# Output bias of the attention projection: two rank-one matmuls per half become one broadcast load and a VectorE add

## The chip, the cores and the metric

The kernel runs on one core of one Trainium2 chip. A core has five engines that each follow their own instruction stream and meet on semaphores: TensorE (PE in the profile; PEld is its weight load), VectorE (DVE), ScalarE (ACT), GpSimd (POOL) and SyncE (SP), which issues the DMAs. The metric is the time of one execution in microseconds of device time, as a median over several runs.

## The reference

One sandwich-normed transformer block in fp32, with B=4 sequences of S=1024 tokens, width D=256, 16 heads of 16 and a hidden width of 1024:

```python
q, k, v = (heads(layernorm(x) @ W.T) for W in (Wq, Wk, Wv))
attn = softmax(causal(q @ k.T / sqrt(16))) @ v
a = attn @ Wo.T + bo
x = x + layernorm(a)
g = layernorm(x)
h = fwht(silu(g @ W1.T) * (g @ W3.T))
x = x + layernorm(h @ W2.T)
```

Neither layernorm has a gain or an offset of its own. `bo` is a vector of 256 numbers, the same for every token. It is added before a layernorm, so it can't be left out.

## The kernel before, in words

All matmuls of the projections keep fp32 accuracy by splitting each operand into a high and a low part (tiles `..._hi`, `..._lo`) and adding three products: hi·hi, hi·lo and lo·hi. The helper `split_products` (L602 is its matmul) does that over two chunks of 128 of the contraction, so six matmuls for one output of 128x256.

The work is cut in two ways. Attention goes by 16 **turns** t=0 to 15, each four heads of one sequence. Everything that is done by tokens (layernorm, projections, feed-forward) goes by 16 **quarters** of 256 tokens. The program is written out, on every engine, as 22 bodies, t=-1 to 20, of 12 steps with two places each; (5,1) below is step 5, place 1. The body of turn t scores, exponentiates and weighs the values of turn t (L694 the scores, L878 the exponential, L735 the values), takes the row maxima of turn t+1 (L717 and the mask L704 on TensorE, reduced by VectorE in L1045), makes q, k and v of quarter t+5 (up to t=10), the output projection of quarter c=t-4 (t=4 to 19), and the feed-forward of quarter f=t-5. Bodies t=16 to 20, called the **tail** here, have no attention left.

What goes where inside a body is fixed by tables. FULL holds for t=4 to 10, LATE for 11 to 15, TAIL for 16 to 20. Each table gives a use of TensorE by step and place; the output projection, called `attn` there, stands at (5,0) in FULL and LATE and at (0,0) in TAIL. Each engine walks the same tables in program order, so an instruction that waits holds up all that stands behind it on its engine. TensorE writes into a ring of seven PSUM banks (`Rp` in the profile); before it reuses a bank, it waits for the semaphore of that bank's reader (`wait_for_banks`).

One `attn` tile is two halves of 128 tokens, each 128x256 in one bank. For each half, TensorE does the six matmuls of `split_products` and then two more (L657): a 128x128 tile of ones, `ones`, against `bo_hi` and `bo_lo`, tiles of 128x256 that hold the two parts of the bias in their first row and zero elsewhere. That adds `bo` to all 128 rows. The second half raises `c_attn`. Then:

- ScalarE copies the bank to SBUF as `an` (L839, through the helper `copy`, so L807 in the profile; `an` is a slice of the tile `work`) and raises `c_raw`.
- VectorE takes the layernorm statistics of `an` (L961, L966, L969), GpSimd makes 1/deviation (`rs`, L1160), VectorE makes the shift (`nmr`, L991), ScalarE normalises (L863), GpSimd adds `x`, and a second layernorm leads to the transposes (L663) for the feed-forward.

Which engine reads a bank, and what it does, stands in that engine's `x_reader` (ScalarE L809 on, VectorE L1011 on). VectorE calls its `x_reader` one place after TensorE's use and ahead of the reduction of the row maxima of that place. In the opening, SyncE loads inputs one after the other; L564 loads `bo` as one row into the tile `On` and three other inputs with it, under the semaphore `rest_in`. VectorE sets `ones`, `bo_hi` and `bo_lo` with memsets (L1127, L1129), and in body t=-1 ScalarE casts the row to `bo_hi` and VectorE subtracts to get `bo_lo` (L956, through `minus_hi`).

Of the kernel before, what the change touches and what calls it, by code (L numbers as in the profile page):

```python
# [27 lines left out]
P = 128  # L28
# [202 lines left out]
def block(nc, x, wqT, wkT, wvT, woT, bo, w1T, w3T, w2T, had, ident, upper, out):  # L231
    ctx = ExitStack()
    with ctx:
# [23 lines left out]
        wo = [sb(f"wo_{n}", [P, KC, D], F32R) for n in ("hi", "lo")]  # L257
        bo_r = [sb(f"bo_{n}", [P, D], F32R) for n in ("hi", "lo")]
        ones = sb("ones", [P, P], F32R)
        w13 = [sb(f"w13_{n}", [P, 2, KC, H], F32R) for n in ("hi", "lo")]  # L260
# [37 lines left out]

        hadF, upF, bo_row = On[:, 0, 0:P], On[:, 0, P:2 * P], On[0:1, 1, 0:D]
        raw_wo = raw[:, 1536:2048].rearrange("p (k n) -> p k n", k=KC)  # L300
# [110 lines left out]
        def _(sp):  # L411
# [150 lines left out]
            for dst, src in ((hadF, had), (upF, upper), (raw_wo, woT.rearrange("(k p) n -> p k n", p=P)),  # L562
                             (bo_row, bo.rearrange("(o n) -> o n", o=1))):
                sp.dma_start(dst, src).then_inc(rest_in, 16)  # L564
# [31 lines left out]
        def _(pe):  # L596
# [22 lines left out]
            def x_part(kind, j, i, n):  # L619
# [31 lines left out]
                elif kind == "attn":  # L651
                    if i == 0:
                        pe.wait_ge(c_ohi, c + 1)
                        pe.wait_ge(c_olo, c + 1)
                    split_products(half, oT, wo, slice(i * P, (i + 1) * P), slice(0, D), KC, stop=False)
                    for n in range(2):
                        mm = nc.tensor.matmul(half, ones[:], bo_r[n][:], start=False, stop=(n == 1))  # L657
                    done = c_attn
                elif kind == "ln2T":
                    if i == 0:  # L660
                        pe.wait_ge(c_xn2, c + 1)
                    for k in range(2):
                        mm = nc.tensor.transpose(half[:, k * P:(k + 1) * P], xn2[:, k, i * P:(i + 1) * P], identF[:])  # L663
                    done = c_T
                elif kind == "ffn":
                    if j == 0 and i == 0:
                        pe.wait_ge(c_hi, f + 1)
                        pe.wait_ge(c_lo, after(c_lo, f + 1))
                    mm = split_products(half, [w13[h][:, i] for h in range(2)], nT, slice(j * P, (j + 1) * P),
                                        slice(0, QT), KC)  # L670
                    done = f_gu
                elif kind == "down":
                    if i == 1:
                        return
                    for k in range(NF):
                        if j == 0:
                            pe.wait_ge(f_lo, after(f_lo, 8 * f + k + 1))
                        for m, (lh, rh) in enumerate(((0, 0), (0, 1), (1, 0))):
                            mm = nc.tensor.matmul(half, hh[lh][:, k, j * P:(j + 1) * P], w2[rh][:, k, :],  # L679
                                                  start=(k == 0 and m == 0), stop=(k == NF - 1 and m == 2))  # L680
                    mm.then_inc(f_down, 1)
                    return
# [107 lines left out]
            def bodies(t, *rest):  # L790
                if t == 4:
                    pe.wait_ge(w2_set, 1)
                    pe.wait_ge(lo_set, 5)
                    pe.wait_ge(w13_set, 3)
# [10 lines left out]
        def _(act):  # L805
# [3 lines left out]
            def x_reader(kind, j, n, reused=True):  # L809
# [22 lines left out]
                elif kind == "maxT":  # L832
                    act.wait_ge(m_T, after(m_T, 2 * u + j + 1))
                    act.wait_ge(mrow_in[j], after(mrow_in[j], 64 * u))
                    copy(mrow[:, j, :], whole[0:32, 0:P]).then_inc(m_row, 1)
                elif kind == "attn":
                    act.wait_ge(c_attn, after(c_attn, c + 1))
                    act.wait_ge(c_x1, after(c_x1, c))
                    copy(an, halves).then_inc(c_raw, 1)  # L839
                elif kind == "ln2T":  # L840
# [45 lines left out]
            def late_weights():  # L886
                act.wait_ge(rest_in, 64)
                act.wait_ge(small_set, 1)
                copy(bo_r[0][0:1, :], bo_row).then_inc(hi_set, 1)
                copy(wo[0][:], raw_wo).then_inc(hi_set, 1)  # L890
# [63 lines left out]
        def _(dve):  # L954
# [56 lines left out]
            def x_reader(kind, j, n):  # L1011
# [6 lines left out]
                elif kind == "qk":  # L1018
                    dve.wait_ge(a_qkhi, after(a_qkhi, 2 * a + j + 1))
                    hi, lo = front_qk(a, j)  # L1020
                    minus_hi(lo, halves, hi).then_inc(a_qklo, 1)
                elif kind == "ln2T":
                    dve.wait_ge(c_hi, c + 1)
# [36 lines left out]
            def split(n):  # L1060
                dst, src, hi = ((wqk[1][:, :, 0:D], raw_q, wqk[0][:, :, 0:D]), (wqk[1][:, :, D:2 * D], raw_k, wqk[0][:, :, D:2 * D]),
                                (wv[1][:], raw_v, wv[0][:]), (bo_r[1][0:1, :], bo_row, bo_r[0][0:1, :]),
                                (wo[1][:], raw_wo, wo[0][:]))[n]
# [3 lines left out]
            def body(t, par, second, maxima, front, wo_stage, ffn_stage):  # L1067
# [4 lines left out]
                for s in range(NS):  # L1072
                    if (t, s) == (-1, 4):
                        split(3)
                        split(4)
                    m = (2 * s, 2 * s + 1) if maxima else ()
# [49 lines left out]
            nc.vector.memset(mhalf[:], -0.5)  # L1126
            nc.vector.memset(ones[:].bitcast(F32), 1.0)  # L1127
            for n in range(2):
                nc.vector.memset(bo_r[n][:].bitcast(F32), 0.0)  # L1129
            nc.vector.memset(spare[:], 0.0).then_inc(small_set, 1)  # L1130
# [158 lines left out]
```

## Time and profile before

| what | value |
| --- | --- |
| runs | 931.10, 932.66, 934.44 us; median 932.66 |
| the profiled execution's own time | 931.87 us |
| its span in the profile | 929.90 us |
| mean granted TensorE clock | 0.986 |
| DMA | 88.20 MB, mean 95 GB/s |

The profile and all its rows are of the one execution of 931.87 us, which is 1.97 us longer than its span. Busy times are sums over an engine's instructions; an engine can be busy without anybody waiting for it, so the page's chain of work (which goes back from the last instruction, always to what released it) tells more of the end than the busy shares do. Matmuls overlap their neighbours: the duration of one in a list is longer than the step from one to the next.

### The profile page before, as it was taken

What the parts mean: (1) busy time and instruction counts of PE and PEld (TensorE: products, weight loads), DVE (VectorE), ACT (ScalarE), POOL (GpSimd) and SP (SyncE); (2) the same over time, 40 slices, a digit from 0 to 9 for tenths busy, and PEclk for the clock granted to TensorE, in tenths of its full rate; (3) what the DMA queues carried; (4) which work ended last, traced back from release to release, by engine and by line L of the source; (5) the groups of instructions that cost most, each with busy time, mean ns of one, the idle gap of its engine ahead of it and who ended that gap; (6) DMA issues with size and microseconds to landing.
All of it is one profiled execution on the core that took longest, in us unless ns stands there. A gap on an engine that the chain in (4) does not pass through costs nothing.

```text
span 929.9 us, 18845 instructions
## 1 busy us (share of the span) xinstructions
PE 868.5 (93%) x6928; PEld 587.5 (63%) x6928; DVE 641.6 (69%) x1306; ACT 524.1 (56%) x909; POOL 317.9 (34%) x533
## 2 busy tenths in 40 slices
PE   4988899899999999999999999999999999998996
PEld 4745445344476676667666676657565656688996
DVE  6767876868876777767677776776777684366553
ACT  3334665665656565656557565656566575744443
POOL 1217422322332323234242323333333434344444
PEclk9988999999999999999999999999999999999998
DMA  4656264243423232322324232122121212121100
GB/s 144 206 174 230 63 217 142 76 135 101 131 79 121 82 126 82 110 77 63 121 86 133 71 109 85 56 67 73 55 75 55 86 55 70 44 64 48 47 13 23
DMA packets 79308, 88.20 MB, mean 95 GB/s; under 512 B 12785, under 2 KB 61554, under 8 KB 79218
## 3 DMA queue, kind: packets, MB, share of 16 engines
q1 hardware_dynamic: 79218, 87.00, 29.7%
q8 instruction: 56, 0.92, 0.4%
q14 instruction: 34, 0.28, 0.1%
HBM read 48.43 MB, written 38.01 MB: 93 GB/s over the span
## 4 chain that ended last, share of the span: by engine, by line
PE 66%; DVE 13%; ACT 10%; issue 5%; POOL 3%; DMA 2%; SPq 1%; POOLq 0%; DVEq 0%; ACTq 0%
PE Rp L602 23%; PE Vp L735 12%; PE Rp L717 10%; PE Rp L679 8%; PE Rp L694 8%; DVE m L1045 6%; ACT Pt L878 6%; PE Rp L704 4%; ACT work L863 1%; DVE st L961 1%; POOL hh_lo L1188 1%; DVE work L1033 1%; DVE hw L1030 1%; POOL rs L1160 1%; DVE work L973 1%
## 5 line engine op out<-in xcount | busy, mean ns | idle before, releaser
L1045 DVE TENSOR_REDUCE m<-Rp 128x2 f32<-128x1024 f32 (+3 forms) x344 | 338.8, 1000 | 89.7 <-PE Rp L694 59.9
L878 ACT ACTIVATE Pt<-Rp 128x1024 f32<-128x1024 f32 (+2 forms) x352 | 292.0, 838 | 99.8 <-PE Rp L717 94.8
L717 PE MATMUL Rp<-Qs,Ks 50*128 50x512 f32 (+3 forms) x768 | 167.0, 439 | 6.2 <-DVE m L1045 3.2
L735 PE MATMUL Vp<-Pt,Vg 128*32 128x512 f32 (+3 forms) x1536 | 167.6, 501 | 3.0 <-POOL Pt L1176 2.5
L694 PE MATMUL Rp<-Ks,Qs 48*128 48x512 f32 (+3 forms) x768 | 146.4, 377 | 22.5 <-DVE m L1045 9.7
L717 PEld LDWEIGHTS Rp<-Qs,Ks 50*128 50x128 f32 x768 | 71.2, 185 | 146.0 <-issue 83.1
L1188 POOL TENSOR_TENSOR hh_lo<-work,hh_hi 128x256 fp32r<-128x256 f32 x128 | 93.3, 738 | 87.2 <-ACT hh_hi L807 87.0
L1030 DVE SCALAR_TENSOR_TENSOR hw<-work,Rp 128x256 f32<-128x256 f32 x128 | 53.7, 420 | 90.7 <-ACT work L848 79.6
L1173 POOL TENSOR_TENSOR spare_p<-spare_p 1x1 f32<-1x1 f32 x128 | 23.7, 185 | 258.3 <-ACT Pt L878 233.7
L602 PE MATMUL Rp<-nT_hi,w_hi 128*128 128x256 f32 x512 | 108.8, 294 | 0.0
L694 PEld LDWEIGHTS Rp<-Ks,Qs 48*128 48x128 f32 x768 | 75.1, 188 | 49.7 <-ACT Pt L878 22.3
L602 PE MATMUL Rp<-nT_lo,w_hi 128*128 128x256 f32 x512 | 101.2, 279 | 0.0
L602 PE MATMUL Rp<-nT_hi,w_lo 128*128 128x256 f32 x512 | 100.6, 278 | 0.0
L1160 POOL TENSOR_TENSOR rs<-ve,mhalf 128x2 f32<-128x2 f32 x64 | 44.5, 695 | 157.7 <-DVE ve L969 157.6
L848 ACT ACTIVATE work<-Rp 128x256 f32<-128x256 f32 x128 | 48.4, 378 | 69.0 <-PE Rp L602 69.0
L1176 POOL TENSOR_SCALAR_AFFINE_SELECT Pt<-Pt 128x512 f32<-128x512 f32 x128 | 80.4, 628 | 0.0
L602 PEld LDWEIGHTS Rp<-nT_hi,w_hi 128*128 128x128 f32 x512 | 77.7, 190 | 1.8 <-issue 1.2
L679 PE MATMUL Rp<-w_hi,hh_hi 128*128 128x256 f32 x256 | 74.7, 292 | 3.9 <-POOL hh_lo L1188 3.9
L602 PEld LDWEIGHTS Rp<-nT_hi,w_lo 128*128 128x128 f32 x512 | 78.0, 188 | 0.0
L602 PEld LDWEIGHTS Rp<-nT_lo,w_hi 128*128 128x128 f32 x512 | 77.9, 188 | 0.0
L807 ACT ACTIVATE work<-Rp 128x256 f32<-128x256 f32 (+2 forms) x50 | 23.9, 477 | 88.3 <-PE Rp L679 71.1
L704 PE MATMUL Rp<-maskB,identB 128*128 128x128 bf16 x512 | 73.6, 226 | 0.0
(117 smaller groups left out, 1296.9 us busy)
## 6 DMA issues: line engine op xcount, KB each, us to landing
Qs<-qk_scratch SPq DMA_DIRECT2D x136, 96.0 KB, 2.2
Ks<-qk_scratch SPq DMA_DIRECT2D x136, 96.0 KB, 2.2
o_scratch<-On SPq DMA_DIRECT2D x32, 256.0 KB, 2.4
qk_scratch<-qk_hi SPq DMA_DIRECT2D x28, 256.0 KB, 3.2
qk_scratch<-qk_hi SPq DMA_DIRECT2D x12, 512.0 KB, 2.8
qk_scratch<-qk_lo SPq DMA_DIRECT2D x24, 256.0 KB, 3.2
work<-in_x SPq DMA_DIRECT2D x21, 256.0 KB, 2.9
work<-o_scratch SPq DMA_DIRECT2D x32, 128.0 KB
```

What stands on the lines that cost most here:

```text
L602: mm = nc.tensor.matmul(dst, left[lh][:, k, lcols], right[rh][:, k, rcols], start=(n == 0), stop=stop and n == 3 * k_chunks - 1)
L679: mm = nc.tensor.matmul(half, hh[lh][:, k, j * P:(j + 1) * P], w2[rh][:, k, :], start=(k == 0 and m == 0), stop=(k == NF - 1 and m == 2))
L694: mm = nc.tensor.matmul(max_banks(k, t)[:, half, :], Qs[par][lo:lo + 48, p, i * P:(i + 1) * P], Ks[par][lo:lo + 48, p, k0:k0 + w], start=T ...
L704: nc.tensor.matmul(max_banks(k, t)[:, half, w - P:w], identB[:], maskB[:], start=False, stop=True).then_inc(m_full, 1)
L717: mm = nc.tensor.matmul(pair("score", 2 * s + p, t)[:, half, at:at + n], Ks[par][lo:lo + 50, pp, kb * P:(kb + 1) * P], Qs[par][lo:lo + 50, ...
L735: mm = nc.tensor.matmul(Vp[32 * h:32 * h + 32, CH - n:CH], Vg[par][:, kb, h, :], Pt[:, s % 2, h, 0:n], start=(kb == 0), stop=(kb == 4 * c ...
L878: nc.scalar.activation(Pt[:, s % 2, 2 * p:2 * p + 2, 0:n], pair("score", 2 * s + p, t)[:, :, 0:n], ACT.Exp, scale=SCALE).then_inc(exp_done, 1)
L1030: nc.vector.scalar_tensor_tensor(hw[:, j % 2, :], th[:, j % 2, :], 1.0, whole[:, 0:QT], ALU.add, ALU.mult)\
L1045: nc.vector.tensor_reduce(dst[:, 2 * p:2 * p + 2], pair("max", k, t)[:, :, 0:w], AX.X, ALU.max, negate=True)\
L1160: nc.gpsimd.tensor_tensor(rs[:, n, :], ve[:, n, :], mhalf[:], ALU.pow).then_inc(s_rs, 1)
L1176: nc.gpsimd.affine_select(out=v, in_=v, compare_op=ALU.is_ge, fill=0.0, base=0, pattern=[[0, HG], [1, P]], channel_multiplier=-1).then_inc ...
L1188: nc.gpsimd.tensor_tensor(hh[1][:, j, :], hf[:, j % 2, :], hh[0][:, j, :].bitcast(F32), ALU.subtract)\
```

## The change

The bias is loaded once, broadcast over all 128 partitions, into a tile `bias` of 128x256. VectorE reads the projection's bank, adds `bias` and writes `an`, with the semaphores that ScalarE's copy had. The two bias matmuls of each half, ScalarE's copy, the tiles `ones`, `bo_hi` and `bo_lo` and what filled them are gone. `lo_set` counts one step less, as one split fewer is made. Nothing else differs; the ring of banks is as before.

```diff
--- before.py
+++ after.py
@@ -255,8 +255,7 @@
         wqk = [sb(f"wqk_{n}", [P, KC, 2 * D], F32R) for n in ("hi", "lo")]
         wv = [sb(f"wv_{n}", [P, KC, D], F32R) for n in ("hi", "lo")]
         wo = [sb(f"wo_{n}", [P, KC, D], F32R) for n in ("hi", "lo")]
-        bo_r = [sb(f"bo_{n}", [P, D], F32R) for n in ("hi", "lo")]
-        ones = sb("ones", [P, P], F32R)
+        bias = sb("bias", [P, D])
         w13 = [sb(f"w13_{n}", [P, 2, KC, H], F32R) for n in ("hi", "lo")]
         w2 = [sb(f"w2_{n}", [P, NF, D], F32R) for n in ("hi", "lo")]
 
@@ -296,7 +295,7 @@
         flat = work[:].rearrange("p a q -> p (a q)")
         raw_q, raw_k, raw_v = (raw[:, i * 512:(i + 1) * 512].rearrange("p (k n) -> p k n", k=KC) for i in range(3))
 
-        hadF, upF, bo_row = On[:, 0, 0:P], On[:, 0, P:2 * P], On[0:1, 1, 0:D]
+        hadF, upF = On[:, 0, 0:P], On[:, 0, P:2 * P]
         raw_wo = raw[:, 1536:2048].rearrange("p (k n) -> p k n", k=KC)
         raw_w2 = raw[:, 2048:4096].rearrange("p (c n) -> p c n", c=NF)
         had_a = flat[:, 0:2048].rearrange("p (c n) -> p c n", c=NF)
@@ -560,7 +559,7 @@
             for a in range(2, 5):
                 load_early(a)
             for dst, src in ((hadF, had), (upF, upper), (raw_wo, woT.rearrange("(k p) n -> p k n", p=P)),
-                             (bo_row, bo.rearrange("(o n) -> o n", o=1))):
+                             (bias[:], bo.rearrange("(o n) -> o n", o=1).to_broadcast([P, D]))):
                 sp.dma_start(dst, src).then_inc(rest_in, 16)
             store_front(0, 0)
             store_front(1, 0)
@@ -652,9 +651,7 @@
                     if i == 0:
                         pe.wait_ge(c_ohi, c + 1)
                         pe.wait_ge(c_olo, c + 1)
-                    split_products(half, oT, wo, slice(i * P, (i + 1) * P), slice(0, D), KC, stop=False)
-                    for n in range(2):
-                        mm = nc.tensor.matmul(half, ones[:], bo_r[n][:], start=False, stop=(n == 1))
+                    mm = split_products(half, oT, wo, slice(i * P, (i + 1) * P), slice(0, D), KC)
                     done = c_attn
                 elif kind == "ln2T":
                     if i == 0:
@@ -790,7 +787,7 @@
             def bodies(t, *rest):
                 if t == 4:
                     pe.wait_ge(w2_set, 1)
-                    pe.wait_ge(lo_set, 5)
+                    pe.wait_ge(lo_set, 4)
                     pe.wait_ge(w13_set, 3)
                 if t == 5:
                     pe.wait_ge(w13_set, 4)
@@ -833,10 +830,6 @@
                     act.wait_ge(m_T, after(m_T, 2 * u + j + 1))
                     act.wait_ge(mrow_in[j], after(mrow_in[j], 64 * u))
                     copy(mrow[:, j, :], whole[0:32, 0:P]).then_inc(m_row, 1)
-                elif kind == "attn":
-                    act.wait_ge(c_attn, after(c_attn, c + 1))
-                    act.wait_ge(c_x1, after(c_x1, c))
-                    copy(an, halves).then_inc(c_raw, 1)
                 elif kind == "ln2T":
                     act.wait_ge(c_T, after(c_T, c + 1))
                     act.wait_ge(f_gu, after(f_gu, 8 * c))
@@ -886,7 +879,6 @@
             def late_weights():
                 act.wait_ge(rest_in, 64)
                 act.wait_ge(small_set, 1)
-                copy(bo_r[0][0:1, :], bo_row).then_inc(hi_set, 1)
                 copy(wo[0][:], raw_wo).then_inc(hi_set, 1)
 
             def hadamard_out():
@@ -1019,6 +1011,11 @@
                     dve.wait_ge(a_qkhi, after(a_qkhi, 2 * a + j + 1))
                     hi, lo = front_qk(a, j)
                     minus_hi(lo, halves, hi).then_inc(a_qklo, 1)
+                elif kind == "attn":
+                    dve.wait_ge(c_attn, after(c_attn, c + 1))
+                    dve.wait_ge(c_x1, after(c_x1, c))
+                    nc.vector.tensor_tensor(an, halves, bias[:].rearrange("p (o d) -> p o d", o=1).to_broadcast([P, 2, D]), ALU.add)\
+                      .then_inc(c_raw, 1)
                 elif kind == "ln2T":
                     dve.wait_ge(c_hi, c + 1)
                     minus_hi(nT[1][:].rearrange("p k t -> p (k t)"), whole, nT[0][:].rearrange("p k t -> p (k t)"))\
@@ -1059,7 +1056,7 @@
 
             def split(n):
                 dst, src, hi = ((wqk[1][:, :, 0:D], raw_q, wqk[0][:, :, 0:D]), (wqk[1][:, :, D:2 * D], raw_k, wqk[0][:, :, D:2 * D]),
-                                (wv[1][:], raw_v, wv[0][:]), (bo_r[1][0:1, :], bo_row, bo_r[0][0:1, :]),
+                                (wv[1][:], raw_v, wv[0][:]),
                                 (wo[1][:], raw_wo, wo[0][:]))[n]
                 dve.wait_ge(hi_set, n + 1)
                 minus_hi(dst, src, hi).then_inc(lo_set, 1)
@@ -1072,7 +1069,6 @@
                 for s in range(NS):
                     if (t, s) == (-1, 4):
                         split(3)
-                        split(4)
                     m = (2 * s, 2 * s + 1) if maxima else ()
                     for place in range(2):
                         if t in (0, 1) and (s, place) == (7, 0):
@@ -1124,9 +1120,6 @@
                     shift(3, f_rs, f + 1, f_nmr)
 
             nc.vector.memset(mhalf[:], -0.5)
-            nc.vector.memset(ones[:].bitcast(F32), 1.0)
-            for n in range(2):
-                nc.vector.memset(bo_r[n][:].bitcast(F32), 0.0)
             nc.vector.memset(spare[:], 0.0).then_inc(small_set, 1)
             for rows in (slice(32, 64), slice(96, 128)):
                 nc.vector.memset(Ks[0][rows, :, :].bitcast(F32), 1.0).then_inc(ones_set[0], 1)
```

The line numbers of the changed kernel are a little lower from there on: VectorE's reduction is L1042, `minus_hi` L948, statistics L953, the shift L983, ScalarE's `copy` L804 and exponential L871; the new add is L1017.

VectorE in body t=13 (LATE; FULL has the same pieces around it), from step 4 to the statistics of `an`. `m0`, `m1` are row maxima, `work` holds `an` and other slices, `st6` layernorm statistics. Before:

```order
L956 TENSOR_TENSOR oT_lo<-work,oT_hi 128x512 [waits c_ohi]
L1030 SCALAR_TENSOR_TENSOR hw<-work,Rp 128x256 [waits f_lo,f_th]
L1033 TENSOR_TENSOR work<-hw,Rp 128x256 [waits f_w]
L1045 TENSOR_REDUCE m1<-Rp 128x2 [waits m_full]
L1045 TENSOR_REDUCE m0<-Rp 128x2 [waits m_full]
L961 BN_STATS st6<-work 128x6 [waits c_raw]
L961 BN_STATS st6<-work 128x6
```

With the change:

```order
L948 TENSOR_TENSOR oT_lo<-work,oT_hi 128x512 [waits c_ohi]
L1027 SCALAR_TENSOR_TENSOR hw<-work,Rp 128x256 [waits f_lo,f_th]
L1030 TENSOR_TENSOR work<-hw,Rp 128x256 [waits f_w]
L1042 TENSOR_REDUCE m1<-Rp 128x2 [waits m_full]
L1017 TENSOR_TENSOR work<-Rp,bias 128x512 [waits c_x1,c_attn]
L1042 TENSOR_REDUCE m0<-Rp 128x2 [waits m_full]
L953 BN_STATS st6<-work 128x6 [waits c_raw]
L953 BN_STATS st6<-work 128x6
```

One instruction is new: the add, between two reductions of row maxima. It waits for `c_attn` and `c_x1`, and the reductions and the statistics stand behind it.

ScalarE in the same body, around the copy of the projection. Before:

```order
L878 ACTIVATE Pt<-Rp 128x1024 [waits pv_done,s_full]
L807 ACTIVATE On<-Vp 128x512 [waits o_out0,pv_done]
L807 ACTIVATE work<-Rp 128x512 [waits c_x1,c_attn]
L807 ACTIVATE hh_hi<-work 128x256 [waits f_h]
L878 ACTIVATE Pt<-Rp 128x1024 [waits s_full]
L807 ACTIVATE mrow<-Rp 32x128 [waits mrow_in0,m_T]
```

With the change:

```order
L871 ACTIVATE Pt<-Rp 128x1024 [waits pv_done,s_full]
L804 ACTIVATE On<-Vp 128x512 [waits o_out0,pv_done]
L804 ACTIVATE hh_hi<-work 128x256 [waits f_h]
L871 ACTIVATE Pt<-Rp 128x1024 [waits s_full]
L804 ACTIVATE mrow<-Rp 32x128 [waits mrow_in0,m_T]
```

The copy, with its waits, is gone; the other instructions keep their order.

VectorE in the tail, body t=17, at places (0,0) to (1,0): `st6`, `mv` and `nmr` first of the feed-forward's layernorm (`f_...`), then of the projection's (`c_...`). Before:

```order
L966 BN_AGGR mv<-st6 128x2 x2
L969 TENSOR_SCALAR ve<-mv 128x2 [waits f_mv]
L991 SCALAR_TENSOR_TENSOR nmr<-mv,rs 128x2 [waits f_rs]
L961 BN_STATS st6<-work 128x6 [waits c_raw]
L961 BN_STATS st6<-work 128x6
```

With the change:

```order
L958 BN_AGGR mv<-st6 128x2 x2
L961 TENSOR_SCALAR ve<-mv 128x2 [waits f_mv]
L1017 TENSOR_TENSOR work<-Rp,bias 128x512 [waits c_x1,c_attn]
L983 SCALAR_TENSOR_TENSOR nmr<-mv,rs 128x2 [waits f_rs]
L953 BN_STATS st6<-work 128x6 [waits c_raw]
L953 BN_STATS st6<-work 128x6
```

Here the add stands ahead of the shift `nmr` of the other layernorm, so that one now also comes after `c_attn`. In the opening (not shown) VectorE loses three memsets and one subtraction, ScalarE one cast, and SyncE's load of `bo` keeps its position and writes 128x256 in place of 1x256. TensorE loses the four L657 of each tile and moves nothing.

## Rows read from the trace of the kernel before

**Rows 1.** The page: busy time, share of the span and count, by engine.

```profile
PE 868.5 (93%) x6928; PEld 587.5 (63%) x6928; DVE 641.6 (69%) x1306; ACT 524.1 (56%) x909; POOL 317.9 (34%) x533
```

**Rows 2.** The page: shares of the chain that ended last, by engine.

```profile
PE 66%; DVE 13%; ACT 10%; issue 5%; POOL 3%; DMA 2%; SPq 1%; POOLq 0%; DVEq 0%; ACTq 0%
```

**Rows 3.** Engines by stretch, for a FULL body (t=7) and a LATE one.

```profile
core 0: us, PE busy (x) PEld busy (x) DVE busy (x) ACT busy (x) POOL busy (x), PEclk, DMA share, GB/s
357.00:411.00 54.00, 53.21 (x437) 36.15 (x435) 39.12 (x83) 32.40 (x59) 17.71 (x31) 1.00 0.30 95
675.00:725.00 50.00, 48.26 (x394) 31.38 (x392) 35.88 (x72) 29.92 (x54) 17.18 (x31) 1.00 0.22 66
```

**Rows 4.** A bias matmul, group by form (count | busy, mean ns | idle).

```profile
L657 PE MATMUL Rp<-bo_hi,ones 128*128 128x256 f32 x32 | 9.3, 290 | 0.0
```

**Rows 5.** The chain in body t=13: start us, us, what.

```profile
698.49 0.24 PE Rp L657 x2
...
699.44 0.23 PE Rp L657 x2
699.67 0.42 PE Rp L717
700.10 0.29 PE Rp L694 x2
...
700.41 1.24 DVE m L1045
...
701.67 0.50 PE Rp L717 x2
```

**Rows 6.** The timeline of that place, VectorE and ScalarE [idle before, releaser].

```profile
699.71 0.60 ACT L807 ACTIVATE work<-Rp 128x512 f32<-128x512 f32 x1 [0.82 <-PE Rp L657]
...
700.41 1.23 DVE L1045 TENSOR_REDUCE m<-Rp 128x2 f32<-128x1024 f32 x1 [1.51 <-PE Rp L694]
```

**Rows 7.** Line 956, VectorE subtractions: duration ns min/median/max, first and last start.

```profile
L956 DVE TENSOR_TENSOR qk_lo<-Rp,qk_hi x28: 681/691/693, 16.2 to 547.3; 128x512 fp32r<-128x512 f32 x28
```

**Rows 8.** Line 1005, a VectorE product of two SBUF tiles, same columns.

```profile
L1005 DVE TENSOR_TENSOR work<-work,oT_hi x16: 680/687/1293, 227.2 to 880.9; 128x512 f32<-128x512 f32 x16
```

**Rows 9.** ScalarE's copy of the projection, group by form.

```profile
L807 ACT ACTIVATE work<-Rp 128x512 f32<-128x512 f32 x16 | 9.6, 598 | 16.2 <-PE Rp L657 16.2
```

**Rows 10.** The chain in body t=16, the first of the tail.

```profile
820.15 0.43 PE Rp L657 x2
...
821.86 0.43 PE Rp L657 x2
```

**Rows 11.** Engines by stretch around that tile (columns as in rows 3).

```profile
814.50:818.50 4.00, 2.82 (x33) 1.21 (x32) 3.25 (x10) 2.04 (x5) 1.45 (x3) 1.00 0.00 0
818.50:822.50 4.00, 3.72 (x22) 3.67 (x19) 0.22 (x1) 1.75 (x4) 1.27 (x1) 0.59 0.19 68
```

**Rows 12.** The timeline of body t=17: statistics, copy, shift, later transpose.

```profile
843.09 0.17 DVE L969 TENSOR_SCALAR ve<-mv 128x2 f32<-128x2 f32 x1
...
843.49 0.60 ACT L807 ACTIVATE work<-Rp 128x512 f32<-128x512 f32 x1 [1.51 <-PE Rp L657]
...
844.07 0.16 DVE L991 SCALAR_TENSOR_TENSOR nmr<-mv,rs 128x2 f32<-128x2 f32 x1 [0.81 <-POOL rs L1160]
...
854.90 0.63 PE L663 MATMUL Rp<-identF,work 128*128 128x128 f32 x4 [0.54 <-DVE work L973]
```

**Rows 13.** The timeline of the opening: bias load, weights, `rest_in` consumer, qk.

```profile
9.27 0.37 SPq L564 DMA_DIRECT2D On<-in_bo  x1
...
10.63 0.63 ACT L807 ACTIVATE wv_hi<-Pt 128x512 fp32r<-128x512 f32 x1 [0.69 <-DMA Pt<-in_wvT]
...
30.09 0.22 DVE L1149 CAST identB<-identF 128x128 bf16<-128x128 f32 x1
...
50.16 0.69 DVE L956 TENSOR_TENSOR qk_lo<-Rp,qk_hi 128x512 fp32r<-128x512 f32 x1 [3.61 <-ACT qk_hi L807]
```

**Rows 14.** The page: DMA issues (count, KB each, median us to landing).

```profile
o_scratch<-On SPq DMA_DIRECT2D x32, 256.0 KB, 2.4
```

## The prediction, made before the changed kernel ran

> **What bounds the kernel now.** I read the page's busy shares first: TensorE is busy 93% of the span, VectorE 69%, ScalarE 56% [rows 1]. A sum over the whole span can hide stages with other limits, so the shares of the chain come next: TensorE holds 66% of it, VectorE 13%, ScalarE 10% [rows 2]. Then the bodies: in one FULL body TensorE is busy 53.21 of 54.00 us at a full granted clock, VectorE 39.12; in a LATE stretch 48.26 and 35.88 of 50.00 [rows 3]. So from t=4 to 15, where twelve of the sixteen projection tiles lie, TensorE sets the pace, and what its stream loses there should shorten the span, if no wait takes its place.
>
> That the bias matmuls are on the path is not settled by the busy share, so I looked for them in the chain of waits. In body t=13 they stand in it as two pairs, one per half: 0.24 at 698.49 and 0.23 at 699.44, followed by the maxima's matmuls (L717) and scores (L694), a VectorE reduction of 1.24 and again L717 [rows 5]. The reader sees two things: the tile's price on the path is 0.24 + 0.23 = 0.47 us, not four times the 290 ns of a single one [rows 4], since matmuls overlap; and right behind it TensorE waits for VectorE, which is the engine that gets the new work.
>
> **Removed on TensorE, t=4 to 15.** The chain goes through the pairs in all twelve bodies, at 0.47 each: 12 × 0.47 = 5.64 us.
>
> **Added on VectorE, t=4 to 14.** The trace has no add of this kind. The nearest row is a VectorE operation of the same shape that reads one PSUM and one SBUF operand: 691 ns, never more than 693 [rows 7]. The lower bound is ScalarE's copy, which moved the same tile alone in 598 [rows 9]; the upper is VectorE's product of two SBUF tiles, mostly 687 but once 1293 [rows 8]. I take 0.69, as the add's sources are those of rows 7. Does it fit? ScalarE saw the tile finished at 699.71 and VectorE began its next reduction at 700.41, after 1.51 of idleness [rows 6]. With the matmuls gone both move 0.47 earlier: the add can start at 699.24 and end at 699.93; the reduction's own matmuls let it start at 699.94. It fits with 0.01 to spare. The eleven bodies with a reduction there have between 0.01 and 0.02, so the cover is exact, not ample: what the add takes above 0.70 comes on the path, once per body, because TensorE waits for that reduction. If it takes 1.29, each body loses 0.60. In t=15 no reduction follows. The wait for `c_attn` itself blocks nothing else: behind it stands that reduction, and behind that the statistics of `an`, which need the add anyway. `an` is written about 0.47 - 0.09 earlier than before, the 0.09 being 691 - 598 ns.
>
> The Trainium skill (Perfetto Trace Analysis, section Optimizing Scalar/DVE Operations) gives VectorE some 125 ns of access overhead on PSUM and ScalarE some 51 ns, and advises to move work from a saturated VectorE to ScalarE, which is this change backwards. The trace agrees on the order of prices, 691 against 598 ns; whether VectorE is saturated at this place is the second rival below.
>
> **ScalarE** loses sixteen copies, 9.6 us busy [rows 9]. In these bodies it waits for TensorE at that place (0.82 of idleness ahead of the copy [rows 6]), so I count nothing.
>
> **The tail, t=16.** The pairs stand on the chain with 0.43 each [rows 10], about twice as long, because the granted clock of that stretch is 0.59 of full speed (a mix of the chip's levels of 1.2 and 2.4 GHz), after a stretch in which TensorE was busy only 2.82 of 4.00 us [rows 11]. Removing 0.86 us of slow matmuls would bring 0.86 if the clock rose at the same point of the work. If it rises at the same moment instead, less work lies ahead of it at the low clock but none of the slow time is saved, and about half is given back, 0.43. I take 0.45, near the low end, since nothing here tells which, and keep 0.43 to 0.86.
>
> **The tail, t=17 to 19.** The pairs are not on the chain there. In t=17 the path goes through the feed-forward's statistics `ve` (until 843.26), GpSimd, the shift at 844.07 after 0.81 of idleness, and then the statistics of `an`; ScalarE had seen `c_attn` at 843.49 [rows 12]. The add can therefore run from 843.26 (`c_attn` now comes at 843.02) to 843.95, inside that idleness. I count nothing. With 1.29 it would end at 844.55 and delay the shift by 0.48 in each of three bodies; if the pairs' 0.47 counts after all, 1.41 more is won. Those are the bounds.
>
> **The opening.** SyncE's load of `bo` keeps its place at 9.27 and grows to 128 KB; twice as much lands within 2.4 us elsewhere [rows 14], and the first consumer of `rest_in` comes at 30.09 [rows 13]. Nothing. The memsets stand ahead of VectorE's first wait, while ScalarE still waits for the weights until 10.63; the subtraction stands ahead of 3.61 of idleness [rows 13]. Nothing again, in either direction.
>
> **Sum:** 5.64 + 0.45 + 0 + 0 = 6.09. Against the profiled execution of 931.87 that is 925.78; the median of the runs lies 0.79 higher, so 932.66 - 6.09 = 926.57, called **926.5**. The most that the bounds allow is 5.64 + 0.86 + 1.41 = 7.91, or 924.75, and the runs went to 1.56 below their median: 923.2, called 923.0. About 0.3%, or 2.8 us, is what a measurement of this kernel can tell from no change: faster ends at 929.86, slower begins at 935.46.
>
> **Rivals.**
> *The add is dearer than its nearest row* (1.29, as in the worst of rows 8). It is on the path where the reduction follows: for it, the exact cover [rows 6]; against it, 28 subtractions of the same kind between 681 and 693. GpSimd work that might stretch it was seen beside that one product; I give it to the four LATE bodies with a reduction, t=11 to 14, and three of the tail: 4 × 0.60 + 3 × 0.48 = 3.8 lost, 2.3 of 6.1 left, **930.4**. Chance 0.05.
>
> *VectorE is the bound at the place of the add.* Then the removed 0.47 was only time in which TensorE would have waited anyway, and 0.69 of new work comes on the path in twelve bodies: 12 × 0.69 - 0.45 = 7.8 more, **940.5**. It decides from n bodies with 0.69 n = 0.47 (12 - n) + 0.45, n = 5.3; slower beyond 0.3% from 8 of 12. For it: the chain passes to VectorE 0.7 us behind the tile [rows 5]. Against: VectorE stood idle 1.51 until that reduction and its releaser is TensorE [rows 6]. Chance 0.06.
>
> *The clock of the tail.* In t=17 TensorE waits 0.54 ahead of the transposes [rows 12]; with 0.47 less work it waits about 1.0, and if a stretch like that of t=16 follows, 4.00 us at 0.59 cost 4.00 × 0.41 = 1.64 [rows 11]. In three bodies: 4.9 of the 6.1 given back, **931.5**. For it: t=16's fall came after idleness. Against: none of t=17 to 19 shows it now. Chance 0.05. The Trainium skill (Perfetto Trace Analysis, section Matmul Optimizations) says that the matmul engine scales its power with utilization, so that matmuls should follow back to back; by that rule removing matmuls from a waiting engine could cost clock, as in this rival, and rows 11 agree in kind.
>
> *The gain is given back at the next wait*, each time: the chain has 10% of ScalarE and 2% of DMA [rows 2], and a body whose maxima or exponentials come at their own pace takes nothing from shorter TensorE work. Then about 0.4 remains of t=16, **932.2**. Against: 53.21 of 54.00 busy [rows 3]. Chance 0.04.
>
> **How the numbers follow.** The forecast has the remaining 0.80. Faster: its 0.80 and 0.01 of the first rival's spread, 0.81. Slower: 0.06. Same: the rest, 0.13. The range goes from 923.0 to 930.0: it holds the forecast with its bounds and the runs' scatter, and leaves the four rivals, 0.20, just outside or at its edge.
>
> **What would show it.** Right: L657 gone from the chain; the add near 691 ns, starting as the projection's last matmul ends; the reduction behind it starting within 0.1 of its matmuls' end; FULL bodies shorter by 0.47; no new stretch of low clock in the tail. Wrong: a chain that passes through the add into the reduction in most bodies (second rival), an add above 0.8 (first), a granted clock below 1 after t=17 (third), or bodies of unchanged length with longer waits of TensorE (fourth).

## The result, and the profile after

Measured together, with five runs each, the medians are 926.70 us with the change (925.24 to 926.97) and 934.44 before; the ratio is 0.9915 with a 95% interval from 0.9896 to 0.9933. Predicted were 926.5 and a gain of 6.1; the change is faster, by 6.3 to 9.7 us on that interval, under one per cent of the whole. The profiled execution took 925.24, with a span of 923.11, which is 6.75 below the span of before.

The busy times and the chain's shares on the page of the changed kernel answer to [rows 1] and [rows 2]:

```profile
PE 859.3 (93%) x6864; PEld 578.6 (63%) x6864; DVE 654.4 (71%) x1318; ACT 515.5 (56%) x892; POOL 318.3 (34%) x533
...
PE 67%; DVE 13%; ACT 10%; issue 5%; POOL 3%; DMA 2%; SPq 1%; POOLq 0%; DVEq 0%; ACTq 0%
```

They show the exchange, 64 matmuls and 16 copies for 16 adds (and the few instructions of the opening that are gone), and hardly anything of where time went. For that I cut each span into stages, at the start of the first matmul of each projection tile (the first L602 of a tile with `wo`, from the timeline; L601 and so on in the changed kernels). All times are in us; the kernels from "repeat" on are the experiments below.

| kernel profiled | start of t=4 | t=4 to 10 | t=11 to 15 | t=16 | t=17 to the end | span |
| --- | --- | --- | --- | --- | --- | --- |
| before | 232.70 | 365.20 | 220.96 | 22.54 | 88.46 | 929.86 |
| changed | 232.65 | 361.77 | 218.26 | 20.29 | 90.14 | 923.11 |
| changed, repeat | 232.95 | 362.19 | 218.17 | 20.35 | 89.09 | 922.74 |
| GpSimd waits in the tail | 234.31 | 362.19 | 218.09 | 20.39 | 88.52 | 923.50 |
| filler copy on ScalarE | 235.43 | 361.87 | 218.97 | 20.38 | 89.39 | 926.05 |
| matmuls out, copy kept | 235.88 | 362.20 | 218.54 | 20.62 | 89.40 | 926.63 |
| read moved, matmuls kept | 237.05 | 365.10 | 220.15 | 22.32 | 88.71 | 933.33 |
| add twice | 236.82 | 364.61 | 219.63 | 20.29 | 89.87 | 931.21 |
| changed, later by 2.2 | 235.14 | 364.00 | 217.92 | 21.87 | 89.51 | 928.44 |
| before, later by 1.4 | 233.38 | 366.64 | 220.83 | 20.73 | 87.98 | 929.56 |

The start of t=4 differs by up to 4.4 us between kernels whose openings are nearly the same program (the changed kernel, its repeat and the one where GpSimd waits are the same program there, at 232.65, 232.95 and 234.31). That goes with the granted clock of the opening, whose mean over the first 230 us is 0.96 in the three profiles that begin t=4 by 232.95 and 0.92 in the two that begin it last. One program alone differs by 1.66 there, so the stages tell more than spans do. Against before, the changed kernel wins 3.43, 2.70 and 2.25 in the three stages up to t=16 and loses 1.68 after; the opening gives 0.05. The forecast for the same columns was 3.29, 2.35, 0.45 and 0.

**The add.** One line of the source, over the whole execution of the changed kernel (duration min/median/max in ns):

```profile
L1017 DVE TENSOR_TENSOR work<-Rp,bias x16: 690/691/693, 234.3 to 878.3; 128x512 f32<-128x512 f32 x16
```

The median of 691 is exactly that of the nearest row [rows 7]. At the place that the forecast worked out, body t=13, the changed kernel's timeline (start us, duration, [idle before <- releaser]) reads:

```profile
694.61 0.69 DVE L1017 TENSOR_TENSOR work<-Rp,bias 128x512 f32<-128x512 f32 x1 [0.40 <-PE Rp L601]
695.29 1.23 DVE L1042 TENSOR_REDUCE m<-Rp 128x2 f32<-128x1024 f32 x1
```

The reduction follows the add without a gap. From the tile's first matmul to the start of that reduction it is 2.87 us before (697.54 to 700.41) and 2.38 with the change (692.91 to 695.29), 0.49 less. So all of the removed 0.47 arrives, and the add costs nothing there, as [rows 6] had let expect.

**Body t=16.** The two stretches that answer to [rows 11] in the changed kernel (columns as there):

```profile
808.30:812.30 4.00, 2.82 (x33) 1.22 (x32) 2.79 (x10) 2.04 (x5) 1.45 (x3) 1.00 0.02 4
812.30:816.30 4.00, 3.72 (x35) 3.66 (x32) 2.05 (x9) 1.96 (x4) 1.29 (x1) 1.00 0.17 66
```

The first is the same as before: TensorE busy 2.82 of 4.00. The second has the full clock, where before it had 0.59 (a mix of 1.2 and 2.4 GHz), and gets 35 matmuls done in place of 22. The forecast had taken the low clock as given.

**The tail.** In body t=17, the timeline of the kernel before, around the shift of the projection's layernorm:

```profile
844.87 0.38 ACT L848 ACTIVATE work<-Rp 128x256 f32<-128x256 f32 x1 [0.78 <-PE Rp L602]
...
846.18 0.16 DVE L991 SCALAR_TENSOR_TENSOR nmr<-mv,rs 128x2 f32<-128x2 f32 x1
...
846.31 1.29 POOL L1182 TENSOR_TENSOR work<-work,x 128x512 f32<-128x512 f32 x1 [0.16 <-ACT work L863]
```

and the same instructions with the change:

```profile
835.95 0.38 ACT L841 ACTIVATE work<-Rp 128x256 f32<-128x256 f32 x1 [2.40 <-PE Rp L601]
...
837.02 0.69 POOL L1153 TENSOR_TENSOR rs<-ve,mhalf 128x2 f32<-128x2 f32 x1 [1.43 <-DVE ve L961]
...
837.67 1.29 POOL L1175 TENSOR_TENSOR work<-work,x 128x512 f32<-128x512 f32 x1
837.75 1.24 DVE L983 SCALAR_TENSOR_TENSOR nmr<-mv,rs 128x2 f32<-128x2 f32 x1
...
839.02 0.60 ACT L856 ACTIVATE work<-work,nmr,rs 128x256 f32<-128x256 f32 x1 [0.84 <-DVE nmr L983]
```

The shift, 128x2 numbers, takes 1.24 in place of 0.16. It starts 0.08 after GpSimd's 128x512 addition, and ends at 838.99 when that has ended (837.67 + 1.29 = 838.96). Before, it had slipped in 0.13 ahead, because the addition still had to wait 0.16 for ScalarE's normalisation. With the change that input is ready, and the addition follows GpSimd's own `rs` at once; the shift needs the same `rs` and comes just too late. The Trainium skill (SBUF — State Buffer, section SBUF: two separate sides) describes a pair of ports that VectorE and GpSimd hold by turns: a VectorE operation with two SBUF inputs blocks until a GpSimd operation that reads SBUF and came first has ended. The trace agrees, to 0.03 us. The add, which reads one operand from PSUM, took its usual 0.69 in t=16 (814.36) although it lay wholly inside such an addition (814.12 to 815.41). The chain of waits of the changed kernel goes through the shift in t=17:

```profile
837.75 1.25 DVE nmr L983
```

and likewise at 859.55 and 881.29 (t=18, t=19). So the price of about 1.1 is on the path three times, less what was waited for anyway.

### The profile page after: what moved, and what is told of

It is laid out like the page before. It is cut to its first block, busy times and chain, and to the rows that moved or that the text cites. A ratio compares the mean times of both kernels' runs of the same rounds, so it can differ in the third digit from the quotient of the medians.

```text
span 923.1 us, 18712 instructions
## 1 busy us (share of the span) xinstructions
PE 859.3 (93%) x6864; PEld 578.6 (63%) x6864; DVE 654.4 (71%) x1318; ACT 515.5 (56%) x892; POOL 318.3 (34%) x533
## 4 chain that ended last, share of the span: by engine, by line
PE 67%; DVE 13%; ACT 10%; issue 5%; POOL 3%; DMA 2%; SPq 1%; POOLq 0%; DVEq 0%; ACTq 0%
PE Rp L601 23%; PE Vp L732 13%; PE Rp L714 10%; PE Rp L676 8%; PE Rp L691 8%; ACT Pt L871 6%; DVE m L1042 5%; PE Rp L701 4%; ACT work L856 2%; DVE st L953 2%; DVE work L1030 1%; POOL hh_lo L1181 1%; DVE hw L1027 1%; DVE work L965 1%; POOL rs L1153 1%
## 5 line engine op out<-in xcount | busy, mean ns | idle before, releaser
L1042 DVE TENSOR_REDUCE m<-Rp 128x2 f32<-128x1024 f32 (+3 forms) x344 | 338.8, 999 | 72.3 <-PE Rp L691 42.5
L871 ACT ACTIVATE Pt<-Rp 128x1024 f32<-128x1024 f32 (+2 forms) x352 | 292.0, 838 | 108.5 <-PE Rp L714 103.6
L601 PE MATMUL Rp<-nT_hi,w_hi 128*128 128x256 f32 x512 | 108.5, 293 | 0.0
L601 PE MATMUL Rp<-nT_lo,w_hi 128*128 128x256 f32 x512 | 101.1, 279 | 0.0
L601 PE MATMUL Rp<-nT_hi,w_lo 128*128 128x256 f32 x512 | 100.6, 278 | 0.0
L601 PEld LDWEIGHTS Rp<-nT_hi,w_hi 128*128 128x128 f32 x512 | 77.5, 189 | 1.8 <-issue 1.2
L601 PEld LDWEIGHTS Rp<-nT_hi,w_lo 128*128 128x128 f32 x512 | 77.9, 188 | 0.0
L601 PEld LDWEIGHTS Rp<-nT_lo,w_hi 128*128 128x128 f32 x512 | 77.7, 188 | 0.0
L676 PE MATMUL Rp<-w_lo,hh_hi 128*128 128x256 f32 x256 | 71.3, 278 | 0.0
```

The costliest lines, as they stand in the source:

```text
L601: mm = nc.tensor.matmul(dst, left[lh][:, k, lcols], right[rh][:, k, rcols], start=(n == 0), stop=stop and n == 3 * k_chunks - 1)
L871: nc.scalar.activation(Pt[:, s % 2, 2 * p:2 * p + 2, 0:n], pair("score", 2 * s + p, t)[:, :, 0:n], ACT.Exp, scale=SCALE).then_inc(exp_done, 1)
L1042: nc.vector.tensor_reduce(dst[:, 2 * p:2 * p + 2], pair("max", k, t)[:, :, 0:w], AX.X, ALU.max, negate=True)\
```

## The experiments

Every kernel was timed against the kernel before on its chip; the first four kernels below ran on one chip and the last four on another, so times are compared across them by the ratios. Medians are in us, with the 95% interval of the ratio in brackets. The mechanisms are read from single profiles, one of each kernel, at the place where each shows; the timed medians scatter by a few tenths of a per cent.

**The changed kernel again.**

> The changed kernel again, unaltered, to see what differs from run to run. Both theories of the tail: in bodies t=17 to 19 VectorE's shift (nmr) takes about 1.24 us again, in place of 0.16 before. For body t=16: if the low clock that the profile of before shows there (0.59 over 4 us) depends on the work, it stays away as in the first profile of the changed kernel; if it comes and goes by chance, it may be back, and the span is then about 1.7 us longer than 923.1.

The median was 926.83 against 933.12, the ratio 0.9930 (0.9906 to 0.9955). In its profile the shift takes 1.23 to 1.24 again in t=17, 18 and 19, and body t=16 is again free of the low clock (20.35). The tail loses 0.63 to before here, less than the 1.68 of the first profile: the loss is there each time, its size is not fixed. Over all ten profiles the six with long shifts take 89.09 to 90.14 from t=17 to the end, the four without 87.98 to 88.71.

**GpSimd waits in the tail.** On the changed kernel:

```diff
                     if (ffn_stage and second or t >= 17) and s == plan.places["y"]:
+                        if 17 <= t <= 19:
+                            pool.wait_ge(c_nmr, c + 1)
                         add_y(y)
```

> Changed kernel, and in bodies t=17 to 19 GpSimd waits for VectorE's shift (nmr) before it adds the residual to the feed-forward's result. Theory 1 (the tail lost 0.6 us per body because GpSimd's add now starts 0.1 ahead of that shift, and the shift can't run beside it): the shift takes 0.16 again, each of the three bodies gets 0.3 to 0.6 shorter, 0.9 to 1.8 us less in all than the changed kernel. Rival (the tail's loss comes from the new add of 0.69 on VectorE, the long shift only stands in idle time): no gain, and up to 0.3 per body lost to GpSimd's wait.

The median was 925.57 against 933.12, the ratio 0.9925 (0.9902 to 0.9947); the changed kernel had 926.83 in the same comparison. The intervals overlap, so the timing alone doesn't decide. The timeline of body t=17 does:

```profile
839.77 0.16 DVE L983 SCALAR_TENSOR_TENSOR nmr<-mv,rs 128x2 f32<-128x2 f32 x1
...
840.01 1.29 POOL L1175 TENSOR_TENSOR work<-work,x 128x512 f32<-128x512 f32 x1 [0.28 <-DVE nmr L983]
```

The shift is back at 0.16, and no long one is left in the tail. From t=17 to the end it takes 88.52, within 0.06 of before, and 0.57 and 1.62 less than the two profiles of the changed kernel, where 0.9 to 1.8 were expected. That is theory 1; the add on VectorE, which is still there, costs the tail nothing that shows. It is the best version so far, though by less than the timing can tell.

**What brings the collision: matmuls or copy?** Two kernels take the change apart. One leaves out the matmuls of before and keeps ScalarE's copy:

```diff
-                    split_products(half, oT, wo, slice(i * P, (i + 1) * P), slice(0, D), KC, stop=False)
-                    for n in range(2):
-                        mm = nc.tensor.matmul(half, ones[:], bo_r[n][:], start=False, stop=(n == 1))
+                    mm = split_products(half, oT, wo, slice(i * P, (i + 1) * P), slice(0, D), KC)
```

> Kernel before without the bias matmuls; ScalarE copies the projection as before, VectorE adds nothing (the bias is left out of the result). Theory 1a (TensorE's earlier matmuls bring the collision in the tail): bodies t=4 to 15 each 0.47 shorter, 5.6 us in all, and the shift of 1.24 is there in t=17 to 19, which costs 0.6 each. Theory 1b (ScalarE's freed time brings it): the shift stays at 0.16 and the tail loses nothing. If the freed ScalarE also gives the bodies t=11 to 14 the extra 0.1 per body that the changed kernel shows over 0.47, they gain just 0.47 here.

The median was 926.79 against 933.12, the ratio 0.9939 (0.9920 to 0.9957). The other keeps the matmuls and moves only the read:

```diff
-                    copy(an, halves).then_inc(c_raw, 1)
...
+                    nc.vector.tensor_tensor(an, halves, bo_r[0][:].bitcast(F32).rearrange("p (o d) -> p o d", o=1).to_broadcast([P, 2, D]), ALU.add)\
+                      .then_inc(c_raw, 1)
```

> Kernel before, all bias matmuls kept, but VectorE reads the projection with an add (of the tile bo_hi, so the bias counts twice in one row) and ScalarE's copy is gone: the move alone. Theory 1a: no collision in the tail, FULL bodies unchanged because the add of 0.69 just fits ahead of the reduction, LATE bodies 0.1 shorter: 0 to 0.6 us less than before. Theory 1b: the collision is there, about 1.8 us more than theory 1a says. Rival, VectorE is the bound at that place: up to 0.69 more in each of twelve bodies, 8 us slower than before.

The median was 930.55 against 933.12, the ratio 0.9981 (0.9960 to 1.0001). With the matmuls out and the copy kept, the timeline of t=17 has the collision:

```profile
841.96 1.29 POOL L1180 TENSOR_TENSOR work<-work,x 128x512 f32<-128x512 f32 x1
842.03 1.24 DVE L989 SCALAR_TENSOR_TENSOR nmr<-mv,rs 128x2 f32<-128x2 f32 x1
```

With the read moved and the matmuls kept, all shifts of t=17 to 19 stay short, and that tail is within 0.25 of before. In us after the first matmul of the tile, body t=17 (t=18 and 19 agree to 0.05):

| kernel profiled | feed-forward's normalisation ends | GpSimd's addition starts | shift starts | shift takes |
| --- | --- | --- | --- | --- |
| before | 4.83 | 4.91 | 4.78 | 0.16 |
| changed | 4.34 | 4.71 | 4.78 | 1.24 |
| GpSimd waits in the tail | 4.35 | 5.03 | 4.79 | 0.16 |
| matmuls out, copy kept | 4.35 | 4.72 | 4.79 | 1.24 |
| read moved, matmuls kept | 4.83 | 4.91 | 4.86 | 0.16 |

Theory 1a holds: without the matmuls, TensorE's feed-forward products come earlier, and with them the normalisation, by 0.48 to 0.49, so that GpSimd's addition no longer waits for it. The shift is tied to another chain and doesn't come earlier with them. Moving the read alone puts the shift off by 0.08, so that it slips in by only 0.05.

The stages give the sum apart as well. The matmuls out bring 3.00 in t=4 to 10 and 2.42 in t=11 to 15; the moved read brings 0.10 and 0.81. Together that is 3.10 and 3.23; the change measured 3.43 and 2.70, its repeat 3.01 and 2.79, so in the LATE bodies the two parts add up to 0.4 to 0.5 more than the change. With the copy kept, the LATE bodies gain 0.48 each on average, the pairs' price and no more, as expected if the extra is ScalarE's. The rival, VectorE as the bound with up to 0.69 in each of twelve bodies, is out: the moved read alone makes neither stage longer.

**ScalarE's freed time.** On the changed kernel:

```diff
+                elif kind == "attn":
+                    act.wait_ge(c_attn, after(c_attn, c + 1))
+                    copy(filler[:], wo[0][:].rearrange("p k n -> p (k n)").bitcast(F32))
```

> Changed kernel, with a copy of the old one's size (128x512, SBUF to SBUF, into a tile that nobody reads) put back on ScalarE where the old copy stood, after the same wait. If ScalarE's freed time is what shortened the bodies t=11 to 14 by more than 0.47 each, they fall back to about 0.47 and the whole takes 0.5 to 1 us more than the changed kernel. The long shift (1.24) in t=17 to 19 stays if TensorE's earlier matmuls bring it, and goes if ScalarE's freed time does.

The median was 926.59 against 933.64, the ratio 0.9922 (0.9892 to 0.9953): the whole doesn't show a loss that the timing could tell from the changed kernel's. The stages do: t=4 to 10 win 3.33, as forecast for seven pairs (7 × 0.47 = 3.29), and t=11 to 15 win 1.99 in place of 2.70 to 2.87. By that, 0.7 to 0.9 us of the gain in the LATE bodies is ScalarE's, which the forecast had at nothing; by the kernel with the copy kept, which wins 2.42 there, it is 0.3 to 0.45. Where it comes in stands in the timeline of t=13, an exponential and the scores of the next step in the kernel before, and the same two with the change:

```profile
700.51 1.01 ACT L878 ACTIVATE Pt<-Rp 128x1024 f32<-128x1024 f32 x1
...
701.67 0.50 PE L717 MATMUL Rp<-Qs,Ks 50*128 50x512 f32 x2
```

```profile
695.04 1.02 ACT L871 ACTIVATE Pt<-Rp 128x1024 f32<-128x1024 f32 x1 [0.47 <-PE Rp L714]
...
696.36 0.51 PE L714 MATMUL Rp<-Qs,Ks 50*128 50x512 f32 x2
```

Before, the exponential came right after the copy and a cast, with no idle time; now ScalarE stands ready and waits 0.47 for the scores. In t=11 to 14 the scores of the next step reuse a bank that this exponential reads and one that VectorE reduced long before (until 698.89), and TensorE waits for both. Before, they start 2.07 behind the scores ahead of them (699.60), 0.15 after the exponential has ended. With the change they start 1.86 behind (694.50), without a wait, and ahead of the end of VectorE's reduction (695.29 + 1.23 = 696.52). So the wait in the chain of [rows 5], which is put down to that reduction because it ended last, was for ScalarE. The step is 2.07 to 2.10 in t=11 to 14 of every profile with a copy on ScalarE and 1.86 to 1.87 in every one without. Before the change the wait was thus 0.21 in each of four bodies, 0.84 in all. The collision stays in spite of the filler:

```profile
841.37 1.30 POOL L1179 TENSOR_TENSOR work<-work,x 128x512 f32<-128x512 f32 x1
841.44 1.24 DVE L987 SCALAR_TENSOR_TENSOR nmr<-mv,rs 128x2 f32<-128x2 f32 x1
```

**Is the cover of the add exact?** On the changed kernel, in t=4 to 14, the same add once more ahead of it, into a tile that nobody reads:

```diff
+                    if c <= 10:
+                        nc.vector.tensor_tensor(filler[:], halves, spread, ALU.add)
```

> Changed kernel, with the add done twice in bodies t=4 to 14 (the first time into a tile that nobody reads). If the cover of the add is exact, as the forecast had it (0.01 to 0.02 us between the add's end and the reduction behind it), every one of the eleven bodies gets 0.65 to 0.7 us longer: 7.2 to 7.7 us, about 934. If VectorE has more room there than the forecast saw, less; if none of it comes on the path, 926.8.

The median was 931.22 against 933.64, the ratio 0.9977 (0.9958 to 0.9996), by the ratios some 4.4 us above the changed kernel, not 7.2. The stage t=4 to 10 is 2.84 longer than in the changed kernel's first profile, and t=11 to 15 is 1.37 longer. In a FULL body (t=7) the timeline shows part of the reason:

```profile
392.36 0.69 DVE L1020 TENSOR_TENSOR filler<-Rp,bias 128x512 bf16<-128x512 f32 x1 [0.47 <-PE Rp L602]
392.97 0.68 DVE L1021 TENSOR_TENSOR work<-Rp,bias 128x512 f32<-128x512 f32 x1
393.57 1.22 DVE L1045 TENSOR_REDUCE m<-Rp 128x2 f32<-128x1024 f32 x1
...
394.11 0.51 PE L715 MATMUL Rp<-Qs,Ks 50*128 50x512 f32 x2
394.93 0.50 PE L692 MATMUL Rp<-Ks,Qs 48*128 48x512 f32 x2 [0.31 <-DVE m L1045]
```

In the changed kernel TensorE has the same two groups at that place, without a wait:

```profile
388.61 0.51 PE L714 MATMUL Rp<-Qs,Ks 50*128 50x512 f32 x2
388.95 0.46 PE L691 MATMUL Rp<-Ks,Qs 48*128 48x512 f32 x2
```

The two adds and the reduction stand end to end, but the reduction starts only 1.21 behind the first add, against 0.69 with one add (386.86 to 387.55): the second add puts it off by 0.52, not by 0.69. What follows an add here can start 0.60 to 0.61 behind it, and with one add the reduction still waited for its own matmuls: it starts 0.46 behind these (387.09), as before the change (0.47 in t=13). One add had about 0.08 to spare, then. TensorE's matmuls for the next maxima (L692) wait for that reduction and come 0.82 behind the scores ahead of them in place of 0.34, so 0.48 of the 0.52 reaches TensorE. In t=8 and 10 these matmuls use other banks and don't wait. The bodies get 0.37 to 0.56 longer in t=4 to 9 and 0.16 to 0.51 in t=11 to 14; t=10 loses nothing. So the cover is nearly exact in most bodies; what the expectation had wrong is mostly the price of a second add.

**The clock of t=16.** Two kernels move the pause in time. In body t=8 (c=4), ahead of the first half, extra matmuls that the real ones overwrite, 19 in the changed kernel and 12 in the kernel before:

```diff
+                    for _ in range(19 if (i, c) == (0, 4) else 0):
+                        nc.tensor.matmul(half, oT[0][:, 0, 0:P], wo[0][:, 0, 0:D], start=True, stop=True)
```

> Changed kernel, with 19 extra matmuls in body t=8 (their result is overwritten), 19 x 0.117 = 2.2 us, so that all that follows comes 2.2 us later. Theory: whether the clock drops in body t=16 depends on the moment at which TensorE's pause there falls, not on the bias matmuls; then the drop should come back, with 1.7 us of its own, and the whole takes 3.9 us more than the changed kernel. Rival: without the bias matmuls there is no drop: 2.2 us more.

> Kernel before, with 12 extra matmuls in body t=8 (their result is overwritten), 12 x 0.117 = 1.4 us. Theory (the moment decides): the clock's drop in body t=16 goes away although all bias matmuls are there, and 1.4 us of added work makes the kernel 0.3 us faster (1.4 - 1.7). Rival (the bias matmuls bring the drop): it stays, and the kernel is 1.4 us slower than before.

For the changed kernel, later, the median was 927.40 against 933.64, the ratio 0.9945 (0.9907 to 0.9984). In its profile the low clock is back, without a bias matmul (columns as in rows 11):

```profile
812.70:816.70 4.00, 2.82 (x33) 1.21 (x32) 2.69 (x10) 2.04 (x5) 1.45 (x3) 1.00 0.00 0
816.70:820.70 4.00, 3.72 (x23) 3.67 (x20) 1.33 (x4) 1.57 (x3) 1.27 (x1) 0.61 0.17 66
```

and body t=16 takes 21.87, 1.58 more than in the changed kernel. The timed ratio moved by 0.0015 from the changed kernel's, some 1.4 us, nearer to the rival's 2.2 than to the 3.9 expected. Five of the seven executions took 925.80 to 927.71, where 3.9 on top of the changed kernel's fastest (923.90, on the other chip) would be 927.80. So most of them seem to have been without the drop, though they have no trace that would show it.

For the kernel before, later, the median was 932.47 against 933.64, the ratio 0.9989 (0.9973 to 1.0005). All bias matmuls are there, and the clock stays up:

```profile
816.50:820.50 4.00, 2.81 (x33) 1.19 (x32) 2.83 (x10) 2.04 (x5) 1.45 (x3) 1.00 0.00 0
820.50:824.50 4.00, 3.72 (x36) 3.68 (x33) 1.06 (x6) 2.33 (x5) 1.29 (x1) 1.00 0.18 68
```

Body t=16 takes 20.73, 1.81 less than before, and 1.4 us of added work gave no slower kernel: the 1.4 of the rival would be a ratio of 1.0015, outside the interval. Shown, then, is that the drop doesn't need the bias matmuls and doesn't always come with them; the pause ahead (2.8 of 4.00 busy) is the same in all four profiles. That the moment decides was forecast for both profiles and came out in both, but it is one execution of each kernel: that the drop comes and goes from execution to execution of the same kernel isn't excluded, and what sets the moment stays open. The Trainium skill (TensorE: Matmul & The Clock Gate, section What's actually happening) says that the chip watches TensorE's activity in windows that run freely of the program, so that the same kernel can count other numbers of slow matmuls from run to run. The two profiles are in line with it, and no run here shows the windows themselves.

## Why the prediction was right, and where it was not

*Removed on TensorE, t=4 to 15, 5.64.* Right in mechanism and size: the stages win 5.42 with the matmuls out alone, and 3.33 against a forecast of 3.29 in the FULL bodies with the filler copy.

*Added on VectorE, 0.69, fits with 0.01 to spare.* Right: the add took 691 ns and cost nothing in t=13, with nearer 0.08 than 0.01 to spare. The remark that what it takes beyond that comes on the path once per body holds for most of the eleven: the second add put the reduction off by 0.52 and cost 0.16 to 0.56 in ten of them, nothing in t=10. The product of [rows 8] took 1.29 not once, as the prediction reads the row, but in four of its sixteen runs, one in each of t=11 to 14; the add never did.

*ScalarE, nothing.* Mis-sized: the experiments put it at 0.3 to 0.9 in t=11 to 15. "It waits for TensorE at that place" was true of the copy, but the exponential behind the copy didn't wait; that was the row to look at. The prediction took the wait behind the tile [rows 5] for one on VectorE; it was TensorE's wait for this exponential, 0.21 in each of four bodies.

*The tail, t=16, 0.43 to 0.86.* The step failed in its premise that the low clock stays. The changed profile wins 2.25: about 0.47 for the pairs at full clock and 1.8 for the drop (1.81 where only the drop went, 1.58 where only it came). Where the drop came back, the removal was worth 22.54 - 21.87 = 0.67, inside the two bounds.

*The tail, t=17 to 19, nothing; bounds from 1.41 won to 1.44 lost.* The add behaved as said, inside the idle time ahead of the first shift. But the step followed only the instruction that was added. It didn't ask what else moves when TensorE's products come 0.47 earlier, and one of those, GpSimd's addition, landed on the second shift: 0.63 lost in one profile of the changed kernel and 1.68 in the other.

*The opening, nothing.* In line: 0.05 up to t=4 in the first profile, less than the scatter of the starts.

So the sum of 6.1 met the 6.75 between the two profiles partly by luck: two misses of about 1.7 have opposite signs. If the 1.8 of the drop is left out, the two profiles of the changed kernel give 4.9 and 5.3, less than the forecast. The timed medians differ by 7.7, and how much of that is the clock isn't known. Of the rivals, the dear add, VectorE as the bound and the gain given back at the next wait didn't happen; no low clock came in t=17 to 19.

## What to carry to other kernels

When an engine's work gets shorter, follow every instruction that it releases, not only the new one: an operation of another engine that comes half a microsecond earlier can land on a third engine's small one, and a 128x2 operation that has to stand behind another engine's large one costs nearly as much (1.24 against 1.29). Where two engines get in each other's way, one semaphore wait that keeps their old order can be cheaper than the collision. A wait's cause in a profile is inferred from what ended last, so compare it with what the program waits for there. And cut spans into stages at the same instruction of both kernels before explaining a total: here the total agreed, and two of its parts didn't.

## What the runs showed of the hardware

A VectorE operation on 128x2 numbers from two SBUF tiles took 1.24 us instead of 0.16 when a GpSimd addition of 128x512 (1.29 us) had begun 0.07 to 0.08 earlier, in each of t=17 to 19 of the six profiles with the matmuls out and no added wait (1.23 to 1.24). A VectorE add of a PSUM and an SBUF operand took 0.69 as ever wholly inside such an addition. The granted clock fell for part of body t=16 or stayed at full after the same pause of TensorE (2.8 of 4.00 us busy), with the same program around it; the drop cost 1.6 to 1.8 us.
